# The last body's gate projection by column groups, and its Laplacian's neighbour sums as tensor products

## The chip, the cores and the metric

The kernel is one program on one core of a Trainium2 chip. The metric is the device time of one execution in microseconds (us); shorter is better. PE is TensorE, DVE is VectorE, ACT is ScalarE, POOL is GpSimd, SP is SyncE.

## What is computed

The input `x` is 8 sequences of 512 tokens with 512 channels, in float32. Two blocks are added to it one after the other: a linear attention block, and a block that takes a reaction-diffusion step and sends each token to one of 8 experts.

```
x = x + _L0_attn_ref(_L0_cond_ref(x, itok_B_0_30, L0_cond_weights), ...)
x = x + _L0_ffn_ref(_L0_cond2_ref(x, condB_zX[:, None], condB_zY[:, None], condB_zR[:, None], 1, 1), ...)
```

The attention block projects four mixtures of each token and the one before (V, K, R and a gate that goes through gelu), runs a recurrence over chunks, normalises each head, multiplies by the gate and projects the result. Between the blocks stands the step on the 512 x 512 plane of each sequence:

```
lap_x = (yp_x[:, :, :-2] - 2.0 * y + yp_x[:, :, 2:]) / (dx * dx)
lap_y = (yp_y[:, :-2, :] - 2.0 * y + yp_y[:, 2:, :]) / (dy * dy)
du_dt = zX[:, :, None] * lap_x + zY[:, :, None] * lap_y + zR[:, :, None] * y * (1.0 - y)
```

with reflected edges. A router then picks the expert with the largest logit for each token, up to 512 tokens an expert, and each expert is a two-layer perceptron whose output is scaled by the router's weight.

## The kernel before

Every engine has its own instruction stream, written out by hand, and semaphores tie the streams together. An engine works strictly in its stream's order: an instruction that waits holds up all that stands behind it.

`attention_bodies` writes ten bodies, one for each step `b` from 0 to 9, and batch `b` runs through three of them. In `body(b)` PE does the projections V, K, R of batch b, the output product of batch b-1, the gate projection of batch b, and the recurrence of batch b over four chunks of 128 tokens. The Laplacian and the routing of a batch come two bodies after its attention, woven between the projections. The last body that has a batch of its own is b = 7; b = 8 and b = 9 are the tail. In them the order differs: `is_last` and `is_before_last` pick out batches 7 and 6. The Laplacian of batch 6 is done on DVE between the chunks of body 7 (`laplacian(b - 1, c)`), that of batch 7 in body 8 (`laplacian_row`, `laplacian_sum`), with the vertical neighbours added up on PE there (`vertical`). Behind the tail come the experts.

A projection multiplies in three passes (`split_product`: high by high, low by high, high by low part) and loops over the four input tiles `tt` outermost, with the four output groups `m` inside, each in its own PSUM bank of `LOW` (banks 0 to 3; `HIGH` is banks 4 to 7). So all four groups end together. `between_g` puts the transposes of batch b-2's `du` and its router logits in between.

A chunk `c` on PE is: `scores`, `k_transpose`, `from_scores` of the chunk before, then in the bodies before the last a tile of the next batch's conditioning product and in the last body `keep_at_work(16)`, which multiplies ones by ones into a bank that nobody reads; then `variance` of the chunk before, `state_product` and `from_state`. On DVE it is four masks (`att`) with `k_decay` after the first, `state_step` (which waits for `state_product`), `normalize` of the chunk before (which waits for ACT's `deviation`, which waits for `variance`), and in the last body one row tile of batch 6's Laplacian:

```
dve.tensor_tensor(lhr[:, 1:D - 1], y[:, 0:D - 2], y[:, 2:D], ALU.add).then_inc(s_lap, 1)
dve.tensor_scalar(lhr[:, 0:D:D - 1], y[:, 1:D - 1:D - 3], 2.0, None, ALU.mult).then_inc(s_lap, 1)
dve.tensor_tensor(lqr, lqr, y, ALU.mult).then_inc(s_lap, 1)
```

and three more with a scalar each, in `laplacian_sums`. The tiles: `lqr` starts as ACT's linear factor of y, `lhr` takes the horizontal neighbours, `x1h` holds four row tiles of y with a halo tile on both sides, `zs` the coefficients zX, zY, zR per batch.

POOL multiplies the decayed receptance (`r_decay`) and issues the indirect transfers that write `du` rows into the experts' slots (`scatter`). In the tail the scatter of batch 7 and the loading of the first expert's rows behind it stand between the attention and the experts. `w_low` makes the low part of an expert's weights.

## Time and profile before

| | |
|---|---|
| median of 3 runs | 1026.33 us (1025.87 to 1027.24) |
| the profiled execution's own time | 1026.46 us |
| its span, first to last instruction | 1024.7 us |
| PE busy | 988.1 us, 96% of the span |
| DVE busy | 730.0 us, 71% |
| ACT busy | 518.4 us, 51% |
| POOL busy | 132.3 us, 13% |
| mean granted TensorE clock | 0.985 of full speed |
| last body's gate projection begins | 709.55 us |
| its first chunk's scores | 726.15 us |
| its last chunk's Laplacian tile ends | 767.4 us |
| output product of batch 7 begins | 775.53 us |
| first expert's first transpose | 820.84 us |

Times inside the span are counted from its start. The shares of busy time are means over the whole program; PE's 96% holds the multiplications of ones too. The stretch that the change touches is 709.5 to 823 us, a ninth of the span, and it is read from its own rows.

### The profile page before, as it was taken

Reading aid. Unit: us, or ns where it says so; the run is one execution under the profiler, and the core shown is the slowest. Engines: PE = TensorE matmul, PEld = TensorE weight load, DVE = VectorE, ACT = ScalarE, POOL = GpSimd, SP = SyncE. Lnnn points to the kernel's source line nnn. Section 1 sums busy time; section 2 is a strip of 40 time slices with the busy share of each in tenths; the row PEclk is TensorE's granted clock in tenths of the full one; section 3 lists DMA queues with packets and bytes.
Section 4 is the critical chain, followed back from the end, with each engine's and each line's share of the span. In section 5 each row is a group of like instructions: output and inputs, shape, how many; then the busy total and the mean of one; then the engine's idle time right before and its main releaser. Section 6 shows DMA issues by size and latency. Waiting matters only on the chain.

```text
span 1024.7 us, 18980 instructions
## 1 busy us (share of the span) xinstructions
PE 988.1 (96%) x7568; PEld 776.4 (76%) x7568; DVE 730.0 (71%) x1461; ACT 518.4 (51%) x843; POOL 132.3 (13%) x102
## 2 busy tenths in 40 slices
PE   8898999999999999999999999999989899999996
PEld 5685786688778868877886788688867778888884
DVE  3677853795879588778958895887699456474742
ACT  4774743573476338346734763483345244444421
POOL 0210010000300020011003000200201103241532
PEclk9899999999999999999999999999998899999998
DMA  9831004002300510130033005101603264858554
GB/s 304 347 130 64 2 1 144 2 1 95 133 2 1 171 58 1 57 140 34 1 103 126 2 1 184 45 0 42 247 24 144 84 225 92 257 101 249 124 91 53
DMA packets 38982, 99.38 MB, mean 97 GB/s; under 512 B 5890, under 2 KB 6146, under 8 KB 34802
## 3 DMA queue, kind: packets, MB, share of 16 engines
q1 hardware_dynamic: 29026, 70.37, 20.3%
q0 software_dynamic: 8864, 27.40, 10.2%
q8 instruction: 58, 0.95, 0.4%
q10 hardware_dynamic: 1008, 0.45, 0.2%
q14 instruction: 26, 0.21, 0.1%
HBM read 58.23 MB, written 35.78 MB: 92 GB/s over the span
## 4 chain that ended last, share of the span: by engine, by line
PE 78%; DVE 10%; DMA 6%; issue 2%; ACT 1%; SPq 1%; POOL 0%; POOLq 0%; DVEq 0%; ACTq 0%
PE bank L488 20%; PE bank L490 19%; PE bank L489 19%; PE bank L502 4%; DMA w_raw<-in_w 3%; PE bank L696 3%; PE bank L603 3%; PE bank L704 2%; PE bank L637 2%; PE bank L682 2%; DVE att L1444 2%; DMA b_sb<-in_b 2%; PE bank L561 1%; DMA att<-in_wproj 1%; PE bank L831 1%
## 5 line engine op out<-in xcount | busy, mean ns | idle before, releaser
L488 PE MATMUL bank<-mix_hi,p_hi 128*128 128x512 f32 x384 | 153.0, 399 | 0.0
L490 PE MATMUL bank<-mix_hi,p_lo 128*128 128x512 f32 x384 | 149.7, 390 | 0.0
L489 PE MATMUL bank<-mix_lo,p_hi 128*128 128x512 f32 x384 | 149.6, 390 | 0.0
L1715 POOL TENSOR_TENSOR rdec<-kr,rpow 128x512 f32<-128x512 f32 x24 | 31.5, 1325 | 592.5 <-PE bank L603 451.2
L1444 DVE TENSOR_TENSOR att<-bank,decay 128x512 f32<-128x512 f32 x128 | 81.3, 681 | 4.3 <-PE bank L696 4.3
L490 PEld LDWEIGHTS bank<-mix_hi,p_lo 128*128 128x128 f32 x384 | 72.1, 188 | 15.1
L488 PEld LDWEIGHTS bank<-mix_hi,p_hi 128*128 128x128 f32 x384 | 72.2, 188 | 13.4
L489 PEld LDWEIGHTS bank<-mix_lo,p_hi 128*128 128x128 f32 x384 | 72.3, 188 | 13.3
L962 ACT ACTIVATE mix_hi<-mixed_even 128x512 fp32r<-128x512 f32 x64 | 40.3, 630 | 79.5 <-DVE mixed_even L1276 54.1
L1763 POOL DMA_INDIRECT out_rows<-res,tok_i x32 | 60.6, 1892 | 143.8 <-DVE res L1677 136.4
L1276 DVE SCALAR_TENSOR_TENSOR mixed_even<-hs,maa_sb,mixed_even 128x512 f32<-128x512 f32 x64 | 47.9, 748 | 18.7 <-ACT mixed_even L948 18.3
L488 PE MATMUL bank<-p_hi,mix_hi 128*128 128x512 f32 x128 | 54.7, 427 | 5.4 <-DVE mix_lo L1282 5.4
L1282 DVE TENSOR_TENSOR mix_lo<-mixed_odd,mix_hi 128x512 fp32r<-128x512 f32 x64 | 45.6, 713 | 19.0 <-ACT mix_hi L962 19.0
L1472 DVE TENSOR_TENSOR w_lo<-w_raw,w_hi 128x2048 fp32r<-128x2048 f32 x16 | 36.6, 2290 | 29.0 <-ACT w_hi L938 22.6
L1181 ACT ACTIVATE sq<-bank 128x512 f32<-128x512 f32 x32 | 19.0, 594 | 72.2 <-PE bank L696 72.2
L1497 DVE SCALAR_TENSOR_TENSOR zt<-yc,lnwb,zt 128x128 f32<-128x128 f32 x128 | 55.3, 495 | 0.0
L1050 ACT ACTIVATE rdec<-bank 128x512 f32<-128x512 f32 x24 | 14.4, 599 | 79.5 <-PE bank L561 79.5
L502 PE MATMUL bank<-xw 128*128 128x512 f32 x112 | 53.4, 597 | 0.0
L948 ACT ACTIVATE mixed_even<-hs,maa_not 128x512 f32<-128x512 f32 x64 | 46.2, 721 | 12.4 <-DVE mix_lo L1282 12.1
L1668 DVE TENSOR_TENSOR ht_lo<-ht,ht_hi 128x512 fp32r<-128x512 f32 x32 | 22.2, 695 | 41.6 <-ACT ht_hi L1214 41.6
L488 PE MATMUL bank<-wo_hi,z_hi 128*128 128x512 f32 x128 | 51.1, 399 | 0.4 <-issue 0.4
L488 PE MATMUL bank<-xt_hi,w_hi 128*128 128x512 f32 x128 | 50.6, 396 | 0.5 <-DVE xt_lo L1662 0.5
(201 smaller groups left out, 2361.7 us busy)
## 6 DMA issues: line engine op xcount, KB each, us to landing
w_raw<-in_w SPq DMA_DIRECT2D x16, 1024.0 KB, 13.7
slots<-du POOLq DMA_DIRECT2D x8, 1032.0 KB
rows_sb<-slots SPq DMA_DIRECT2D x8, 1032.0 KB, 7.8
xw<-in_x SPq DMA_DIRECT2D x32, 256.0 KB, 3.1
xw<-in_wcond SPq DMA_DIRECT2D x32, 256.0 KB, 3.6
x1h<-in_x SPq DMA_DIRECT2D x8, 1024.0 KB, 4.8
out_rows<-x1h SPq DMA_DIRECT2D x8, 1024.0 KB
x1h<-x1h SPq DMA_DIRECT2D x16, 224.0 KB
```

What stands on the lines that cost most here:

```text
L488: pe.matmul(dst, lhs_hi, rhs_hi, start=start, stop=False)
L489: pe.matmul(dst, lhs_hi, rhs_lo, start=False, stop=False)
L490: return pe.matmul(dst, lhs_lo, rhs_hi, start=False, stop=stop)
L502: last = pe.matmul(dst[:], xw[:, 0, r, ms], xw[:, 1, r, :], start=False, stop=r == KT - 1)
L948: act.activation(mixed[t % 2][:], hs[:, tt, 1:T + 1], ACT.Copy, scale=maa_not[:, p, tt:tt + 1]).then_inc(s_scaled, 1)
L962: act.activation(mix_hi[:, t % RING, :], mixed[t % 2][:], ACT.Copy).then_inc(s_mhi, 1)
L1276: dve.scalar_tensor_tensor(m, hs[:, tt, 0:T], maa_sb[:, p, tt:tt + 1], m, ALU.mult, ALU.add).then_inc(s_mixed, 1)
L1282: dve.tensor_tensor(mix_lo[:, t % RING, :], mixed[t % 2][:], mix_hi[:, t % RING, :].bitcast(F32), ALU.subtract).then_inc(s_mix, 1)
L1444: dve.tensor_tensor(att[:, i, :], HIGH[i][:], decay[:, i, :, :].rearrange("p h q -> p (h q)"), ALU.mult).then_inc(s_mask, 1)
L1472: dve.tensor_tensor(w_lo[:, e, w, :, :], w_raw[:, e, w, :, :], w_hi[:, e, w, :, :].bitcast(F32), ALU.subtract).then_inc(s_wlo, 1)
L1497: dve.scalar_tensor_tensor(z_chunk(zt, c)[:, g], yc[:, c % 2, g * P:(g + 1) * P].rearrange("p (q r) -> p r q", r=KT), lnwb[:, 1, g:g + 1], ...
L1763: pool.indirect_dma_start(out, bass.IndirectOffsetOnAxis(tok_i[:, e, r:r + 1], 0), res[:, e, r, :], None, compute_op=ALU.add).then_inc(s_a ...
```

## The change

In body 7 the gate projection is taken apart into its four output groups (`gate_group`). Group 0 stands where the projection began, then the transposes and logits of batch 5 with group 1 among them; groups 2 and 3 stand inside chunk 0, behind `scores` and `k_transpose`. ACT evaluates gelu on each group as it ends (`gate_evac`). The transposes and logits of batch 5 use other banks.

The Laplacian of batch 6 takes its four neighbours from PE: `neighbours` multiplies the row tiles by `diag`, two diagonal matrices with zX and zY of batch 6 on the diagonal, into bank 3, in five multiplications. DVE keeps the product with y and one addition. The filler `keep_at_work` in the four chunks is gone. `deviation` and `normalize` of chunk 2 stand in chunk 3 instead of in body 8, `z_high` of chunk 1 goes ahead of `deviation` of chunk 3, `w_low` of the first expert's first weights stands behind the last Laplacian sum, no longer behind the router of batch 7, and the small `memset` moves into chunk 0.

```diff
@@ transpose_bank, logit_bank @@
+            if is_last(b + 2):
+                return (LOW[0], LOW[2])[k % 2]
...
+            def gate_group(b, m):
+
+                dst = (LOW[3], LOW[3], LOW[3], LOW[0])[m]
+                if m == 0:
+                    pe.wait_ge(s_pev, b.at(16, 4 * PG_))
+                elif m < KT - 1:
+                    pe.wait_ge(s_pev, b.at(16, 4 * PG_ + m))
+                ms = slice(m * P, (m + 1) * P)
+                for tt in range(KT):
+                    pe.wait_ge(s_mix, b.at(16, 4 * PG_ + tt + 1))
+                    ins = split_product(dst[:], p_hi[:, PG_, tt, ms], p_lo[:, PG_, tt, ms], mix_hi[:, tt, :],
+                                        mix_lo[:, tt, :], tt == 0, tt == KT - 1)
+                ins.then_inc(s_proj, 1)
...
+            def neighbours(b, n):
+
+                r = LAP_ORDER[n]
+                dst, y = LOW[3], x1h[:, r + 1, :]
+                if n == 0:
+                    pe.wait_ge(s_diag, 2)
+                    pe.wait_ge(s_x1, b.at(4, 4))
+                    pe.wait_ge(s_halo, b.at(96, 96))
+                    pe.wait_ge(s_pev, (b + 1).at(16, 16))
+                else:
+                    pe.wait_ge(s_lap, b.at(20, 5 * n))
+                pe.matmul(dst[:], diag[:, 1, :], x1h[:, r, :], start=True, stop=False, skip_group_check=True)
+                pe.matmul(dst[:], diag[:, 1, :], x1h[:, r + 2, :], start=False, stop=False, skip_group_check=True)
+                pe.matmul(dst[:, 1:D], diag[:, 0, :], y[:, 0:D - 1], start=False, stop=False, skip_group_check=True)
+                pe.matmul(dst[:, 0:D - 1], diag[:, 0, :], y[:, 1:D], start=False, stop=False, skip_group_check=True)
+                pe.matmul(dst[:, 0:D:D - 1], diag[:, 0, :], y[:, 1:D - 1:D - 3], start=False, stop=True,
+                          skip_group_check=True).then_inc(s_near, 1)
...
-                if b.exists():
+                if b.exists() and not is_last(b):
                     project(b, PG_, LOW, free_g, between_g)
+                elif b.exists():
+                    gate_group(b, 0)
+                    du_transpose(b - 2, 0)
+                    du_transpose(b - 2, 1)
+                    logits(b - 2, 0)
+                    du_transpose(b - 2, 2)
+                    logits(b - 2, 1)
+                    du_transpose(b - 2, 3)
+                    gate_group(b, 1)
+                    logits(b - 2, 2)
+                    logits(b - 2, 3)
...
-                    else:
-                        pe.wait_ge(s_pev, b.at(16, 16))
-                        keep_at_work(16)
+                    elif c == 0:
+                        gate_group(b, 2)
+                        gate_group(b, 3)
                     if c == 0 and (b - 2).exists():
                         prefix(b - 2)
+                    if is_last(b):
+                        neighbours(b - 1, c)
                     if c > 0:
                         variance(b, c - 1)
                         state_ready(b, c)
...
                 else:
-                    keep_at_work(8)
+                    neighbours(b - 1, KT - 1)
                 variance(b, KT - 2)
                 from_scores(b, KT - 1)
...
             def laplacian(b, n):
-                laplacian_terms(b, n)
-                laplacian_sums(b, n)
+
+                r = LAP_ORDER[n]
+                lqr = lq_of(b)[:, n % 2, :]
+                dve.wait_ge(s_lq, b.at(4, n + 1))
+                dve.tensor_tensor(lqr, lqr, x1h[:, r + 1, :], ALU.mult).then_inc(s_lap, 4)
+                dve.wait_ge(s_lap, b.at(20, 5 * n + 4))
+                dve.wait_ge(s_near, n + 1)
+                dve.tensor_tensor(du_of(b)[:, r, 0:D], LOW[3][:], lqr, ALU.add).then_inc(s_lap, 1)
...
+                if is_last(b):
+                    for a in range(2):
+                        dve.tensor_scalar(diag[:, a, :], ident, zs[:, a, B - 2:B - 1], None, ALU.mult).then_inc(s_diag, 1)
...
                     for n in range(KT):
                         laplacian_sum(b - 1, n)
+                    w_low(Step(0, 0), 0, 0)
                 if is_last(b - 2):
                     router(b - 2, 0)
                     router(b - 2, 1)
-                    dve.wait_ge(s_pv, 16 * B)
-                    w_low(Step(0, 0), 0, 0)
...
+                    if c == KT - 1 and is_last(b):
+                        normalize(b, KT - 2)
                     if is_last(b):
                         laplacian(b - 1, c)
```

The order of the streams at three places. First PE in chunk 1 of body 7, from the transposes of K (into bank 2) to the product of the state with the decayed receptance; `sq,cst` is the variance, `v_sb,kdec` the state product. Before:

```order
L650 MATMUL bank2<-cst,kr 128x128 [waits s_st]
L696 MATMUL bank0<-att,v_sb 32x128 [waits s_mask,s_pev]
L716 MATMUL bank3<-ones 128x128 [waits s_pev]
L716 MATMUL bank3<-ones 128x128 x15
L704 MATMUL bank0<-sq,cst 128x512 [waits s_sq]
L659 MATMUL bank2<-v_sb,kdec 32x32 [waits s_rdec,s_kdec,s_st,s_rt]
L682 MATMUL bank1<-rdec,state 32x128 x16
```

And in the changed kernel, at the same place:

```order
L695 MATMUL bank2<-cst,kr 128x128 [waits s_st]
L743 MATMUL bank0<-att,v_sb 32x128 [waits s_mask,s_pev]
L613 MATMUL bank3<-x1h,diag 128x512 [waits s_lap]
L614 MATMUL bank3<-x1h,diag 128x512
L615 MATMUL bank3<-x1h,diag 128x511
L616 MATMUL bank3<-x1h,diag 128x511
L617 MATMUL bank3<-x1h,diag 128x2
L751 MATMUL bank0<-sq,cst 128x512 [waits s_sq]
L704 MATMUL bank2<-v_sb,kdec 32x32 [waits s_rdec,s_kdec,s_st,s_rt]
L729 MATMUL bank1<-rdec,state 32x128 x16
```

The five products with `diag` stand where the filler stood, ahead of the variance and the state product, and the first of them waits for DVE's Laplacian tile of the chunk before, which reads bank 3.

Second, DVE at the end of chunk 3 of body 7, from the last masks (`att`) to the output product's low part `z_lo`. Before:

```order
L1444 TENSOR_TENSOR att<-bank7,decay 128x512 [waits s_pv,s_sc]
L1306 TENSOR_TENSOR xw<-x1h 128x510
L1307 TENSOR_SCALAR xw<-x1h 128x2
L1309 TENSOR_TENSOR hs<-hs,x1h 128x512 [waits s_lq]
L1317 SCALAR_TENSOR_TENSOR hs<-xw,zs,hs 128x512 [waits s_lap]
L1319 SCALAR_TENSOR_TENSOR hs<-x1h,zs,hs 128x512 [waits s_lap]
L1322 SCALAR_TENSOR_TENSOR xw<-x1h,zs,hs 128x512 [waits s_up_row]
L1485 TENSOR_TENSOR z_lo<-zt,z_hi 128x16x32 [waits s_zhi]
L1492 SCALAR_TENSOR_TENSOR yc<-yc,lnwb,sq 128x128 [waits s_sd]
```

And now:

```order
L1524 TENSOR_TENSOR att<-bank7,decay 128x512 [waits s_pv,s_sc]
L1572 SCALAR_TENSOR_TENSOR yc<-yc,lnwb,sq 128x128 [waits s_sd]
L1572 SCALAR_TENSOR_TENSOR yc<-yc,lnwb,sq 128x128 x3
L1577 SCALAR_TENSOR_TENSOR zt<-yc,lnwb,zt 128x4x32 [waits s_nrm,s_pev]
L1577 SCALAR_TENSOR_TENSOR zt<-yc,lnwb,zt 128x4x32 [waits s_nrm] x3
L1374 TENSOR_TENSOR hs<-hs,x1h 128x512 [waits s_lq]
L1377 TENSOR_TENSOR xw<-bank3,hs 128x512 [waits s_near,s_lap]
L1565 TENSOR_TENSOR z_lo<-zt,z_hi 128x16x32 [waits s_zhi] x2
```

Six instructions of the Laplacian tile have become two, the second reads bank 3, and the normalisation of chunk 2 now stands ahead of the tile.

Third, DVE in the tail. Before, at the end of the router of batch 7 (its slots, and `trash`, are its last rows) and behind it:

```order
L1434 TENSOR_TENSOR slot_i<-rs,trash 128x4 [waits s_rt]
L1435 TENSOR_SCALAR du<-trash 128x4
L1436 COPY du<-rs 128x4
L1438 TENSOR_SCALAR trash<-trash 128x4 [waits s_rt]
L1472 TENSOR_TENSOR w_lo<-w_raw,w_hi 128x2048 [waits s_whi,s_pv]
L1472 TENSOR_TENSOR w_lo<-w_raw,w_hi 128x2048 [waits s_whi,s_scat]
L1472 TENSOR_TENSOR w_lo<-w_raw,w_hi 128x2048 [waits s_whi]
```

Now, between the last Laplacian sums and the first rows of that router:

```order
L1423 SCALAR_TENSOR_TENSOR du<-bank4,zs,du 128x512 [waits s_lv,s_lap]
L1423 SCALAR_TENSOR_TENSOR du<-bank5,zs,du 128x512 [waits s_lv,s_lap]
L1552 TENSOR_TENSOR w_lo<-w_raw,w_hi 128x2048 [waits s_whi]
L1457 TENSOR_TENSOR lg<-bank4,rb_sb 128x32 [waits s_log]
L1460 TENSOR_REDUCE rs<-lg 128x4 [waits s_rt]
```

One of the low weight products has moved from behind the router to ahead of it.

## Rows read from the trace of the kernel before

**Rows 1.** Timeline of PE, last body's gate projection and first chunk (start, length)
```profile
709.55 0.39 PE L488 MATMUL bank<-mix_hi,p_hi 128*128 128x512 f32 x1
...
710.23 0.39 PE L488 MATMUL bank<-mix_hi,p_hi 128*128 128x512 f32 x1
...
726.15 1.51 PE L637 MATMUL bank<-kr 32*128 32x128 f32 x32
...
728.09 3.74 PE L716 MATMUL bank<-ones 128*128 128x128 f32 x32
...
732.10 0.46 PE L659 MATMUL bank<-v_sb,kdec 128*32 128x32 f32 x32
```

**Rows 2.** Timeline of DVE, first chunk and start of the second
```profile
733.34 0.28 DVE L1460 COPY state<-bank 128x128 f32<-128x128 f32 x1
...
737.67 0.69 DVE L1306 TENSOR_TENSOR xw<-x1h 128x510 f32<-128x510 f32 x1
...
741.32 0.68 DVE L1444 TENSOR_TENSOR att<-bank,decay 128x512 f32<-128x512 f32 x1
...
744.62 1.33 DVE L1466 TENSOR_TENSOR st_decayed<-state,wpow 128x128 f32<-128x128 f32 x1
```

**Rows 3.** Windows by chunk of the last body: busy time of each engine, clock, DMA
```profile
741.30:752.00 10.70, 9.08 (x166) 7.54 (x166) 10.56 (x23) 2.84 (x6) 3.34 (x4) 1.00 0.21 78
...
761.30:767.50 6.20, 3.40 (x34) 1.50 (x34) 6.05 (x11) 2.50 (x5) 0.00 (x0) 1.00 0.00 0
```

**Rows 4.** Timeline of PE, second chunk: variance, state product, filler of the third
```profile
739.84 1.02 PE L704 MATMUL bank<-sq,cst 128*128 128x512 f32 x2
742.74 0.61 PE L659 MATMUL bank<-v_sb,kdec 128*32 128x32 f32 x32 [1.89 <-DVE kdec L1450]
...
747.13 1.05 PE L716 MATMUL bank<-ones 128*128 128x128 f32 x7
```

**Rows 5.** Timeline of ACT, the same chunk: end of the deviation
```profile
741.62 0.63 ACT L1189 ACTIVATE sq<-sq 128x512 f32<-128x512 f32 x1
```

**Rows 6.** Timeline of POOL: the last decay of that body
```profile
744.54 1.26 POOL L1715 TENSOR_TENSOR rdec<-kr,rpow 128x512 f32<-128x512 f32 x1 [0.56 <-PE bank L682]
```

**Rows 7.** Timeline of DVE after the last chunk: normalisation and low parts
```profile
771.51 1.14 DVE L1492 SCALAR_TENSOR_TENSOR yc<-yc,lnwb,sq 128x128 f32<-128x128 f32 x4
...
773.95 1.48 DVE L1485 TENSOR_TENSOR z_lo<-zt,z_hi 128x512 fp32r<-128x512 f32 x2
```

**Rows 8.** The chain that ended last, in time: start, length, work
```profile
770.21 4.94 PE bank L603 x32
...
789.13 0.86 PE bank L578 x2
...
798.39 3.72 PE bank L603 x32
```

**Rows 9.** Timeline of PE: two matmuls of the last output product
```profile
775.53 0.76 PE L488 MATMUL bank<-wo_hi,z_hi 128*128 128x512 f32 x1 [0.39 <-issue]
...
779.40 0.40 PE L489 MATMUL bank<-wo_lo,z_hi 128*128 128x512 f32 x1
```

**Rows 10.** Windows of 4 us at the output product (clock is the third from last)
```profile
772.00:776.00 4.00, 3.61 (x19) 3.54 (x19) 3.84 (x13) 0.67 (x2) 0.00 (x0) 0.55 0.00 0
```

**Rows 11.** Timeline of DVE: last batch's residual, last sum, router, low weights
```profile
781.00 0.69 DVE L1351 TENSOR_TENSOR x1h<-bank,x1h 128x512 f32<-128x512 f32 x1
...
796.30 0.75 DVE L1343 SCALAR_TENSOR_TENSOR du<-bank,zs,du 128x512 f32<-128x512 f32 x1 [0.97 <-PE bank L579]
...
802.13 0.19 DVE L1377 TENSOR_TENSOR lg<-bank,rb_sb 128x32 f32<-128x32 f32 x1 [5.09 <-PE bank L603]
...
806.77 2.29 DVE L1472 TENSOR_TENSOR w_lo<-w_raw,w_hi 128x2048 fp32r<-128x2048 f32 x1
```

**Rows 12.** Timeline of POOL: the first of the last four scatters
```profile
807.74 2.15 POOL L1735 DMA_INDIRECT slots<-du,slot_i  x1 [19.89 <-ACT du L1059]
```

**Rows 13.** Line L1735 over the run: ns least/median/most, first and last start
```profile
L1735 POOL DMA_INDIRECT slots<-du,slot_i x28: 956/965/2154, 272.0 to 812.7; - x28
```

More of the change, by code:

```diff
@@ L139, in build @@
         slot_i = sb("slot_i", [P, 2, KT], I32)
+        diag = sb("diag", [P, 2, P])
         b1_sb = sb("b1_sb", [P, E, KT])
@@ L281, in build @@
         s_gscaled = sem("s_gscaled")
+        s_diag = sem("s_diag")
+        s_near = sem("s_near")
         s_rdec = sem("s_rdec")
@@ L557, in du_transpose @@
                     pe.wait_ge(s_dev, b.at(4, k - 1))
+                elif is_last(b + 2):
+                    pe.wait_ge(s_pev, (b + 2).at(16, 4 * PG_))
                 else:
@@ L597, in logits @@
                         pe.wait_ge(s_sd, (b + 1).at(4, 3))
-                    elif not is_last(b):
+                    elif not is_last(b) and not is_last(b + 2):
                         pe.wait_ge(s_x1, (b + 1).at(4, 3))
@@ L610, in prefix @@
                 pe.wait_ge(s_rt, b.at(NR, RT_COUNT))
-                if (b + 2).exists():
+                if is_last(b + 2):
+                    pe.wait_ge(s_rt, b.at(NR, RT_BANK))
+                elif (b + 2).exists():
                     pe.wait_ge(s_pev, (b + 2).at(16, 4 * PG_ + 2))
@@ L627, in scores @@
                                 pe.wait_ge(s_mask, b.at(16, 4 * (c - 1) + i + 1))
+                            elif is_last(b):
+                                pe.wait_ge(s_x1, (b - 1).at(4, i + 1))
                             elif (b - 2).exists() and i < 2:
@@ L643, in bank_of_state @@
                     wait(pe, s_st, b.at(5, (1, 3)[c - 1]))
+                elif is_last(b):
+                    pe.wait_ge(s_dev, (b - 2).at(4, 4))
                 else:
@@ L667, in bank_of_y @@
                     pe.wait_ge(s_rt, (b - 2).at(NR, RT_PREFIX))
+                elif is_last(b):
+                    pe.wait_ge(s_pev, b.at(16, 4 * PG_ + 4))
                 else:
@@ L1007, in proj_evac, with gate_evac @@
                     act.preload_act_table_set(EXP_LN)
+            def gate_evac(b, m, src):
+                act.wait_ge(s_proj, b.at(16, 4 * PG_ + m + 1))
+                act.activation(zt[:, m, :].rearrange("p (r q) -> p r q", r=KT),
+                               src[:].rearrange("p (q r) -> p r q", r=KT), ACT.Gelu).then_inc(s_pev, 1)
             def lap_factor(b, n):
@@ L1068, in body @@
                     mix_high(b, 4)
-                if before:
+                if before and now:
                     deviation(b - 1, KT - 2)
@@ L1083, in body @@
                     z_high(b - 1, 0)
+                if is_last(b - 1):
+                    z_high(b - 1, 1)
                 if now:
@@ L1096, in body @@
                     mix_high(b, 9)
+                if before and now:
+                    z_high(b - 1, 1)
                 if before:
-                    z_high(b - 1, 1)
+                    z_high(b - 1, 2)
                 if is_last(b - 1):
                     du_evac(b - 2)
-                if before:
-                    z_high(b - 1, 2)
                 if now:
@@ L1127, in body @@
                         p_high(4)
-                for r in range(2):
+                if is_last(b):
+                    act.preload_act_table_set(GELU)
+                    gate_evac(b, 0, LOW[3])
+                    du_evac(b - 2)
+                    for m in range(1, KT):
+                        gate_evac(b, m, LOW[0] if m == KT - 1 else LOW[3])
+                    act.preload_act_table_set(EXP_LN)
+                for r in range(2 if not is_last(b) else 0):
                     if lap:
@@ L1132, in body @@
                         cond_high(b + 1, r)
-                if now:
+                if now and not is_last(b):
                     proj_evac(b, PG_, LOW)
@@ L1174, in body @@
                     if c == KT - 1:
+                        if is_last(b):
+                            deviation(b, KT - 2)
                         squares(b, c)
@@ L1513, in body @@
                     z_low(b - 1, 0)
+                if before and now:
                     normalize(b - 1, KT - 2)
@@ L1621, in body @@
                             mixed_low(b + 1, 3)
+                    if c == 0 and is_last(b):
+                        dve.wait_ge(s_proj, 16 * B)
+                        dve.memset(du_alt[:, :, META_TOKEN + 1:EW], 0.0).then_inc(s_init, 1)
                     if c == 0 and last:
                         router(b - 2, 1)
+                    if c == KT - 1 and is_last(b):
+                        normalize(b, KT - 2)
                     if is_last(b):
```

9 lines of the change are left out of this document (2 added, 7 removed).

## The prediction, made before the changed kernel was run

> **What bounds the kernel now.** I read the shares of busy time first, in the table above: PE 96% of the span, DVE 71%. That mean hides the last body, where PE multiplies ones to stay busy. So I went to the windows by chunk and to the timelines of PE and DVE there. From 741.3 to 752.0 DVE works for 10.56 of 10.70 us; in the last chunk PE is busy for only 3.40 of 6.20 us [rows 3]. Chunk stage of body 7: DVE is the bound. One round there is the four masks, the state step, a normalisation and a Laplacian tile.
>
> Behind it the bound changes hands. The output product of batch 7 begins at 775.53 [rows 9], directly after DVE's last low parts, which begin at 773.95 and take 1.48 us [rows 7]; the logits on PE end almost at the same moment, at 775.15 [rows 8]. From there PE, and then the router, scatter and load that lie in line, set the time of the first expert. After that all moves as a block. So the change is worth what it moves at three points: the start of the output product, the end of the last Laplacian sum (796.30 [rows 11]), and the end of the last scatter.
>
> **The gate projection.** Three matmuls take 0.68 us (709.55 to 710.23 [rows 1]), so a group of twelve takes 2.7 us. Two groups move behind the scores, which then begin 5.4 us sooner, at about 720.7 and not 726.15 [rows 1]. The work itself is the same: with groups 2 and 3 behind the scores, PE is at 728.1 where it was before (728.09 [rows 1]). There the filler and the small prefix product stood, 4.0 us until the state product at 732.10. Now the prefix stands there (about 0.4 us) in the shadow of gelu on the last group, and then the neighbour products.
>
> **The neighbour products.** The trace has the same kind of matmul: an identity by a float32 tile of 512 columns takes 0.86 us for its pair of instructions [rows 8]. Four of them and one of two columns (0.2 us, by the short logits matmuls at 0.1 to 0.15 us each [rows 8]) make 3.64 us. In chunk 0 they begin near 728.9 and end at 732.5, so the state product is 0.4 us later than before on PE. DVE, done with its masks by 728, waits for it and makes its state step at about 733.0, where before it came at 733.34 [rows 2]. Of the 5.4 us, 0.3 us arrive. Two edits cost nothing on this path: gelu of the first two groups runs on ACT while PE multiplies on, and the diagonals are two short DVE instructions ahead of a wait for the residual's load. SP waits for the last gate group before it loads the first experts' weights, so these start 2.7 us later; ACT first reads them in chunk 2, some 25 us on, which covers it.
>
> **The rounds.** From the state step to the Laplacian tile DVE needs 4.33 us as before (733.34 to 737.67 [rows 2]), which holds the second half of batch 5's router. The tile took 3.65 us (737.67 to 741.32). Now it is one product of 0.69 us and one addition from PSUM, priced by a mask at 0.68 us: 1.37 us [rows 2]. Tile 0 ends at about 738.8, 2.5 us sooner.
>
> But the next neighbour products wait for exactly that tile, since there is one bank for them, and variance and state product are queued behind them on PE. One round is then: hand-over 0.1, neighbour products 3.64, from the start of the variance to the end of the deviation 2.41 (739.84 [rows 4] to 742.25 [rows 5]), hand-over 0.05, normalisation 2.44 (771.51 to 773.95 [rows 7]), tile 1.37: 10.0 us. DVE's masks (3 us) lie inside it. Before, a round took 10.7 and 9.3 us with all six instructions. The tile's saving of 2.3 us a round is turned into a wait for PE.
>
> In the first of these rounds POOL's decay of 1.26 us [rows 6] falls on the normalisation. Before, it fell on a small state instruction, which took 1.33 us [rows 2], no less than the decay itself. I take 1.3 us for it, with 0 and 1.6 as bounds. The tiles end at 738.8, 750.1, 760.1 and, as the normalisation of chunk 2 now goes ahead of it, 770.1. Before they ended at 741.3, 752.0, 761.3 and 767.5 [rows 3]. After the last, two low parts (1.48) and then, as before, 4.02 us from the start of the last normalisation to the output product (771.51 to 775.53 [rows 7, 9]): 770.1 + 1.5 + 4.0 = 775.6. On PE the transposes of batch 6 follow the tile (2.0 us of the 2.7 from 767.5 to the logits at 770.21 [rows 8]; the rest was a wait for ACT, which is free now, and is a bound), and then 32 logits matmuls: 772.1 + 3.7 = 775.8, with 3.72 us by the same matmuls later in the line [rows 8]. **The start of the output product stays where it was**, 775.7 against 775.53: +0.2 us. By the bounds of the parts (POOL 0 to 1.6, half a us each on the three rounds) it lies between 773.0 and 777.5.
>
> **The clock.** In the window 772 to 776 the granted clock averages 0.55, so it is at the lower of its two levels, 1.2 GHz, for most of it [rows 10]. The logits then need 4.94 us, not 3.72 [rows 8], and the output product runs at half speed from 775.53 until about 779.40, where the matmul row is 0.40 us and no longer 0.76 [rows 9]. That costs 3.9 / 2 = 1.9 us, against the full level of 2.4 GHz. What went before: from 761.3 on PE was busy 3.40 of 6.20 us, then came transposes, then 5 us of logits matmuls of 8 columns. In the changed kernel the neighbour products fill PE until about 764 and the logits phase is shorter, so I expect the full level at the output product. The product then ends 1.9 - 0.2 = 1.7 us sooner. The DVE side gains less: the residuals begin at 781.00 [rows 11], behind the router, whose first half still waits for the logits; only the prefix inside the output product comes about 1 us sooner. The vertical sums also need the halo rows, sent after the third residual. Between 1.0 and 1.7 us I take **1.3 us** at the last sum.
>
> **The low weights.** The first scatter of batch 7 took 2.15 us [rows 12]; the median of 28 of its kind is 0.965 us [rows 13]. DVE's low weight product ran from 806.77 for 2.29 us [rows 11], across its start at 807.74. Moved ahead of the router it lies in a wait of 5.09 us for the logits [rows 11], which covers its 2.29 us; without that cover it would cost these. The scatter is in the line to the first expert, so **1.2 us** are gained. The Trainium skill (GPSIMD Engine Reference, section 1, Specifications) says that POOL shares its SBUF interfaces with VectorE, with contention where DVE has two SBUF inputs; that is this product's form.
>
> **Sum.** 0 (start) - 1.3 - 1.2 = -2.5 us against the profiled execution's 1026.46 us, which is 0.13 above the median: 1023.9 us. A change of 0.2% (2.05 us) is about what a measurement of this kernel can tell from none.
>
> **The rivals.**
> - *The clock dips again at the output product* (22%). The logits are still short matmuls that follow a wait. Then the 1.3 us are not gained: 1025.2.
> - *The clock dips once among the chunks* (8%). PE's other work in a round is 4.4 us (742.74 to 747.13 [rows 4]), a little less in chunk 0, so with the filler gone it waits nearly 3 us before tile 0 ends and over 2 before tile 1. For it speaks that a fall came after a thin stretch; against it that PE waited 1.89 us there before at full clock [rows 4]. Half speed for one set of neighbour products adds up to 3.6 us, half of it by my estimate: 1025.7.
> - *The other side: the filler was needed* (6%). If the clock stays low through the rounds, each set with its variance costs 4.5 us more. It decides from 4.6 us on (2.5 lost and 2.1 beyond), one round at the lower level; two rounds give 1032.9. Against it: the neighbour products are dense.
> - *The scatter is not shortened* (8%): the long one was the first of its group for another reason. 1025.1.
> - *The rounds are shorter* (14%): POOL's decay misses the normalisation (-1.3) and the tail gains its full 1.7: 1022.3.
>
> The Trainium skill (TensorE: Matmul & The Clock Gate, Part 1) says that throttled is the default state and that activity releases it, which speaks against taking the filler out. By that rule the third rival is the result, 1033; by the row the clock held through waits of 1.89 us in the same chunks, and the sum stays 1023.9.
>
> **The numbers.** My forecast has 42%, and its own range is 1023.0 to 1025.0. The range 1022.0 to 1026.8 takes in all cases but the other side and the far bounds of the start. Faster by over 0.2%, below 1024.3: most of the forecast (36%), the shorter rounds (14%) and a little of the others: 0.52. Slower by over 0.2%: 0.07. Within: 0.41.
>
> **What would show it.** Scores at 720.7, and a state step that waits on PE until 733.0. Neighbour products of 3.6 us that begin right after each tile. Tiles ending near 738.8, 750.1, 760.1 and 770.1, with DVE idle in each round. Full clock at the output product. A first scatter under 1.1 us. I am wrong if the matmuls with the diagonals take other than 0.86 us, if the clock falls elsewhere, or if the output product begins outside 775 to 776.5.

## The result, and the profile after

The changed kernel takes 1031.88 us (median of 20 runs, 1026.44 to 1037.20); the kernel before, run beside it, 1026.24 us (20 runs, 1024.35 to 1028.55). The ratio is 1.0049, 95% interval 1.0035 to 1.0062: slower by half a per cent. The forecast was 1023.9 us, and faster more likely than not. The spread is a result too: 11 us after, 4 us before. It goes with the clock: of the twenty executions of the changed kernel the fastest, 1026.44 us, has a mean granted clock of 0.986, and the four at 1034.2 us and above have 0.975 or 0.976.

The profiled execution took 1035.56 us, its span 1033.8 us, mean granted clock 0.976 of full speed (before 0.985). Its gate projection begins at 708.33 us and not at 709.55 [rows 1], so where two profiles are compared in this stretch, the start of each counts. First the timeline of PE in the chunks of the last body (start, length, instruction, and in brackets how long PE had been idle before it and what ended that):

```profile
721.25 1.17 PE L680 MATMUL bank<-kr 32*128 32x128 f32 x32
...
729.28 1.10 PE L613 MATMUL bank<-x1h,diag 128*128 128x512 f32 x2 [0.43 <-ACT zt L1072]
730.21 1.02 PE L614 MATMUL bank<-x1h,diag 128*128 128x512 f32 x2
...
732.99 0.46 PE L704 MATMUL bank<-v_sb,kdec 128*32 128x32 f32 x32
...
739.32 2.08 PE L613 MATMUL bank<-x1h,diag 128*128 128x512 f32 x2 [3.17 <-DVE xw L1377]
741.19 1.91 PE L614 MATMUL bank<-x1h,diag 128*128 128x512 f32 x2
...
746.02 1.10 PE L751 MATMUL bank<-sq,cst 128*128 128x512 f32 x2
...
753.48 1.13 PE L613 MATMUL bank<-x1h,diag 128*128 128x512 f32 x2 [2.26 <-DVE xw L1377]
...
763.66 1.13 PE L613 MATMUL bank<-x1h,diag 128*128 128x512 f32 x2 [0.89 <-DVE xw L1377]
...
770.85 1.13 PE L751 MATMUL bank<-sq,cst 128*128 128x512 f32 x2 [1.40 <-ACT yc L1259]
773.77 3.68 PE L582 MATMUL bank<-cst,xw 128*128 128x128 f32 x16 [1.80 <-DVE xw L1377]
777.24 6.84 PE L642 MATMUL bank<-rw_sb,kr 128*128 128x8 f32 x32
```

The scores come at 721.25 where they came at 726.15 [rows 1]. The first neighbour products take 732.99 - 729.28 = 3.7 us. The second set waits 3.17 us for DVE's tile, then the products follow each other after 1.7 to 1.9 us (the last after 1.3) and not after 0.86: 6.70 us until the variance at 746.02. The third and fourth follow shorter waits and run at the pace of the first. Before the transposes (L582) PE waits 1.40 and 1.80 us, the transposes take 3.68 us and the logits behind them 6.84, against 4.94 before and 3.72 where PE was at full speed [rows 8]. In the kernel before, the same two waits are 1.17 and 0.27 us, and the transposes take 1.97:

```profile
766.11 1.12 PE L704 MATMUL bank<-sq,cst 128*128 128x512 f32 x2 [1.17 <-ACT yc L1182]
767.51 1.97 PE L561 MATMUL bank<-cst,xw 128*128 128x128 f32 x16 [0.27 <-DVE xw L1322]
```

The windows of the same kernel (length; PE, PEld, DVE, ACT, POOL busy with counts; granted clock; DMA) say why:

```profile
736.00:740.00 4.00, 0.83 (x9) 0.50 (x2) 3.76 (x17) 1.08 (x2) 1.00 (x1) 0.83 1.05 388
740.00:744.00 4.00, 4.00 (x6) 1.59 (x5) 2.26 (x4) 0.00 (x0) 2.89 (x3) 0.50 0.86 318
744.00:748.00 4.00, 4.00 (x59) 1.94 (x62) 0.38 (x2) 0.81 (x2) 0.00 (x0) 0.82 0.19 71
...
772.00:776.00 4.00, 2.23 (x11) 2.23 (x12) 3.97 (x11) 2.65 (x5) 0.00 (x0) 0.59 0.30 70
776.00:780.00 4.00, 4.00 (x21) 4.00 (x19) 2.68 (x6) 2.09 (x4) 0.00 (x0) 0.50 0.46 195
```

PE is busy for 0.83 of 4 us while DVE finishes the router and tile 0, and the clock goes from 2.4 to 1.2 GHz; it is back within 744 to 748. It falls again at 772 to 776 and stays at the lower level through the transposes, the logits and the first matmuls of the output product, until about 789.8. That is some 17 us (a mean of 0.59 in the first window puts the fall at 772.7), where before it was 7 (772.4 to 779.4 [rows 9, 10]).

DVE's timeline shows what each step of the tiles became:

```profile
733.53 0.29 DVE L1540 COPY state<-bank 128x128 f32<-128x128 f32 x1 [5.00 <-PE bank L704]
...
738.58 0.69 DVE L1377 TENSOR_TENSOR xw<-bank,hs 128x512 f32<-128x512 f32 x1
...
747.59 0.29 DVE L1543 TENSOR_TENSOR state<-bank,st_decayed 128x128 f32<-128x128 f32 x1 [5.33 <-PE bank L704]
...
748.54 2.16 DVE L1572 SCALAR_TENSOR_TENSOR yc<-yc,lnwb,sq 128x128 f32<-128x128 f32 x4 [0.34 <-ACT sq L1266]
...
758.72 0.29 DVE L1543 TENSOR_TENSOR state<-bank,st_decayed 128x128 f32<-128x128 f32 x1 [2.31 <-PE bank L704]
...
769.86 1.14 DVE L1572 SCALAR_TENSOR_TENSOR yc<-yc,lnwb,sq 128x128 f32<-128x128 f32 x4 [3.87 <-ACT sq L1266]
...
773.03 0.69 DVE L1377 TENSOR_TENSOR xw<-bank,hs 128x512 f32<-128x512 f32 x1
...
805.46 0.75 DVE L1423 SCALAR_TENSOR_TENSOR du<-bank,zs,du 128x512 f32<-128x512 f32 x1 [0.97 <-PE bank L600]
```

DVE, which was busy for 10.56 of 10.70 us in a round [rows 3], now waits in each: 5.00, 5.33 and 2.31 us for PE's state product, and 3.87 us for ACT's deviation, which waits for PE's variance. The last sum is at 805.46, 9.2 us later than before [rows 11]. What came behind it as planned is the scatter, 0.96 us and not 2.15 [rows 12], on POOL:

```profile
817.67 0.96 POOL L1820 DMA_INDIRECT slots<-du,slot_i  x1 [22.24 <-ACT du L1125]
```

### The profile page after: what moved, and what is told of

Its sections match the earlier page's. It is cut to its first block, busy times and chain, and to the rows that moved or that the text cites. A ratio compares the mean times of both kernels' runs of the same rounds, so it can differ in the third digit from the quotient of the medians.

```text
span 1033.8 us, 18831 instructions
## 1 busy us (share of the span) xinstructions
PE 995.7 (96%) x7496; PEld 776.4 (75%) x7496; DVE 722.0 (70%) x1447; ACT 519.0 (50%) x843; POOL 130.6 (13%) x102
## 3 DMA queue, kind: packets, MB, share of 16 engines
q0 software_dynamic: 8864, 27.40, 10.2%
## 4 chain that ended last, share of the span: by engine, by line
PE 82%; DVE 8%; DMA 5%; ACT 2%; issue 2%; SPq 1%; POOL 0%; POOLq 0%; DVEq 0%; ACTq 0%
PE bank L493 20%; PE bank L495 19%; PE bank L494 19%; PE bank L507 4%; PE bank L642 3%; PE bank L743 3%; PE bank L751 3%; PE bank L680 2%; PE bank L729 2%; DMA w_raw<-in_w 2%; DMA b_sb<-in_b 2%; PE bank L582 1%; PE bank L891 1%; DMA att<-in_wproj 1%; PE bank L695 1%
## 5 line engine op out<-in xcount | busy, mean ns | idle before, releaser
L1572 DVE SCALAR_TENSOR_TENSOR yc<-yc,lnwb,sq 128x128 f32<-128x128 f32 x128 | 39.5, 370 | 17.8 <-ACT sq L1266 17.8
L495 PE MATMUL bank<-wo_hi,z_lo 128*128 128x512 f32 x128 | 51.3, 401 | 0.0
L494 PE MATMUL bank<-p_lo,mix_hi 128*128 128x512 f32 x128 | 51.0, 398 | 0.0
## 6 DMA issues: line engine op xcount, KB each, us to landing
w_raw<-in_w SPq DMA_DIRECT2D x16, 1024.0 KB, 13.6
```

Of the source, the lines that this page charges most:

```text
L494: pe.matmul(dst, lhs_hi, rhs_lo, start=False, stop=False)
L495: return pe.matmul(dst, lhs_lo, rhs_hi, start=False, stop=stop)
L1572: dve.scalar_tensor_tensor(y, y, lnwb[:, 0, g:g + 1], sq[:, c % 2, g * P:(g + 1) * P], ALU.mult, ALU.mult).then_inc(s_nrm, 1)
```

## The experiments

Eleven other kernels and the changed one again, each timed against the kernel before in its own group of runs. A ratio is to the kernel before; lines are each kernel's own.

**1. The filler back inside the chunks.** The changed kernel, with `keep_at_work` ahead of the neighbour products of chunks 1 to 3, into a bank that nobody reads.

```diff
                     if is_last(b):
+                        if c > 0:
+                            bank_of_y(b, c)
+                            keep_at_work((0, 12, 8)[c], LOW[c % 2])
                         neighbours(b - 1, c)
...
+                    keep_at_work(3, LOW[2])
                     neighbours(b - 1, KT - 1)
```

> The changed kernel with products of ones put back into PE's waits between the chunks (12, 8 and 3 of them, in banks that are free there), ahead of the neighbour products. Theory A (PE's waits with no filler let the clock fall, and the neighbour products then run at the lower level): no half-speed neighbour products, the rounds end near 738.8, 750, 760 and 770, and the time falls by about 3 us against the changed kernel, to 1028 to 1029, with the dip at the transposes and logits left. Rival B (the clock falls whatever PE multiplies, because the rounds are ordered differently): as the changed kernel, 1031 to 1032.

Measured: 1028.70 us (1024.94 to 1035.04), ratio 1.0025 (1.0007 to 1.0044). Every window from 736 to 768 has clock 1.00 and the second set of products starts every 0.86 us, but the fall before the transposes remains, and this execution took 1035.04 us:

```profile
768.00:772.00 4.00, 1.53 (x4) 0.71 (x5) 3.97 (x11) 3.48 (x7) 0.00 (x0) 0.84 0.00 0
772.00:776.00 4.00, 4.00 (x22) 4.00 (x20) 3.80 (x11) 2.49 (x5) 0.00 (x0) 0.50 0.75 264
```

So the stretch in chunk 1 is at most one cause of several. The intervals of this ratio and the changed kernel's overlap; that the stretch does cost is shown by experiments 2 and 3.

**2. Filler ahead of the last variance and of the transposes too.** As 1, and

```diff
                 elif is_last(b - 1):
+                    keep_at_work(5, LOW[2])
                     variance(b - 1, KT - 1)
+                    keep_at_work(7, LOW[2])
                     for k in range(KT):
                         du_transpose(b - 2, k)
```

> The changed kernel with products of ones in all its waits from chunk 1 to the transposes of batch 6: the 12, 8 and 3 of the earlier run, and 5 and 7 ahead of the last variance and of the transposes. Theory A (thin stretches of PE let the clock fall; the long dip at the transposes begins because PE waited there): the transposes run at full clock, the dip is at most 7 us and not 14, and the time falls by 2 to 3 us against the run with filler in the chunks alone, to 1025.5 to 1026.5. Rival B2 (the logits products of 8 columns alone bring the long dip): no change, 1028 to 1029.

Measured: 1025.80 us (1024.41 to 1028.97), ratio 0.9995 (0.9984 to 1.0007). PE's timeline: transposes and logits at full speed, the output product 7.8 us sooner than in the changed kernel.

```profile
770.86 1.97 PE L582 MATMUL bank<-cst,xw 128*128 128x128 f32 x16 [0.26 <-DVE xw L1383]
772.66 3.64 PE L642 MATMUL bank<-rw_sb,kr 128*128 128x8 f32 x32
776.16 0.73 PE L493 MATMUL bank<-wo_hi,z_hi 128*128 128x512 f32 x1
```

One dip is left, behind the logits:

```profile
772.00:776.00 4.00, 4.00 (x39) 4.00 (x37) 3.75 (x11) 2.25 (x5) 0.00 (x0) 1.00 0.64 246
776.00:780.00 4.00, 4.00 (x15) 3.37 (x15) 2.48 (x17) 1.30 (x3) 0.00 (x0) 0.57 0.00 0
```

This is the forecast's kernel with its clock, except at the output product. Its tiles end at 739.3, 750.5, 760.7 and 770.8: the rounds are 11.2, 10.2 and 10.1 us, as worked out (11.3, 10, 10). The loss against before is gone; a gain is not there.

**3. Only the filler of 2's second part.** The changed kernel with the 5 and the 7 alone.

> The changed kernel with products of ones only in PE's two waits ahead of the last variance (5) and of the transposes of batch 6 (7), and none between the chunks. Theory A (each wait lets the clock fall by itself, and the two costs add up: 3.1 us in the chunks and 2.9 behind them by the two earlier runs): the long dip at the transposes goes, the dips in the chunks stay, 1028.5 to 1029. Rival: the dips in the chunks bring the later one on, and filler behind them alone gains under 1 us, 1031.

Measured: 1029.82 us (1028.80 to 1031.15), ratio 1.0037 (1.0025 to 1.0049). The dip in the chunks is there (0.84, 0.50, 0.81 from 736 to 748), transposes and logits take 1.97 and 3.64 us. From the changed kernel (1.0049) to this one is 0.0012, and from this one to experiment 2 0.0042; by way of experiment 1 the two parts are 0.0030 and 0.0024. Their sum, 0.0054 or 5.5 us, is measured; how it divides is known only within these pairs, 2.5 to 4.3 us for the chunks and 1.2 to 3.1 us for the transposes. The time lies between the two expected, a little nearer to that of costs that simply add up.

**4. The kernel before, without its filler.**

```diff
-                    else:
-                        pe.wait_ge(s_pev, b.at(16, 16))
-                        keep_at_work(16)
...
-                else:
-                    keep_at_work(8)
```

> The kernel before without the products of ones between the chunks of the last body, and nothing else. Theory A: PE then waits 4 to 6 us a chunk, the clock falls there and all of PE's small products take longer; DVE stays the bound of a round, so 2 to 5 us slower than before, 1028 to 1031. Rival B: no change, 1026.

Measured: 1028.58 us (1027.95 to 1030.40), ratio 1.0022 (1.0013 to 1.0030). The clock is at its lower level in the chunks of the old kernel also: the variance of chunk 0 takes 2.08 us, not about 1.0 [rows 4], and the windows show it.

```profile
736.00:740.00 4.00, 2.25 (x6) 0.50 (x2) 3.89 (x8) 1.59 (x3) 3.13 (x3) 0.50 0.29 107
740.00:744.00 4.00, 3.54 (x84) 3.00 (x88) 3.96 (x10) 1.52 (x3) 2.23 (x3) 0.50 0.47 175
```

PE was not the bound there, so most is hidden, but 2.3 us come through. The filler was worth that by itself.

**5. The scales of chunk 2 where they stood before.** The changed kernel with `deviation` and `normalize` of chunk 2, and `z_high` of chunk 1, back in body 8.

```diff
-                        if is_last(b):
-                            deviation(b, KT - 2)
                         squares(b, c)
...
-                    if c == KT - 1 and is_last(b):
-                        normalize(b, KT - 2)
```

> The changed kernel with the deviation, normalisation and high parts of chunk 2 where the kernel before has them, behind the last Laplacian tile. Theory E (putting the normalisation ahead of the tile holds the tile, and with it the transposes and logits, for the variance): the last tile ends some 5 us earlier in its round, the output product begins 1 to 2 us earlier, and PE's wait before the transposes shrinks, so the long dip is shorter: 1028 to 1030. Rival: the time stays at 1031 to 1032, as the scales must be made anyway before the output product.

Measured: 1029.64 us (1028.12 to 1031.71), ratio 1.0031 (1.0018 to 1.0044). The last tile comes only 4.7 us after the third, PE waits 1.21 us and no second time, and the transposes take 1.91 us, at full speed. The logits wait for ACT and take 5.08 us; the output product begins at 778.73. Moving the scales ahead of the tile did make the wait in which the clock fell; the rest of the loss, with dips at 736 to 744 and 748 to 756, is independent of it. The gain of 0.0018 by itself is not clear of the intervals.

**6. The gate groups alone.** The changed kernel with the Laplacian on DVE as before and the filler back in chunks 1 to 3.

```diff
-                    if is_last(b):
-                        neighbours(b - 1, c)
+                    if is_last(b) and c > 0:
+                        keep_at_work(16)
...
-                dve.tensor_tensor(lqr, lqr, x1h[:, r + 1, :], ALU.mult).then_inc(s_lap, 4)
-                dve.tensor_tensor(du_of(b)[:, r, 0:D], LOW[3][:], lqr, ALU.add).then_inc(s_lap, 1)
+                laplacian_terms(b, n)
+                laplacian_sums(b, n)
```

> The changed kernel with the Laplacian of batch 6 whole on DVE again and the filler back in chunks 1 to 3: gate groups, the moved scales and the low weights alone. Theory C (the groups' 5.4 us were lost behind the neighbour products): the state product of chunk 0 comes at about 728.6 and the state step with it, DVE's four rounds start 4.5 us sooner and take what they took before: 1021 to 1023. Rival: below 1 us of gain, 1025 to 1026, as the router and the last scales take it back.

Measured: 1023.07 us (1020.53 to 1029.85), ratio 0.9974 (0.9953 to 0.9995). DVE's first state step, which waits 5.00 us for PE in the changed kernel, waits 0.77 us here. It comes 19.4 us after the start of the gate projection (707.72), where before it came 23.8 us after it [rows 1, 2], so 4.4 us sooner (the 16 multiplications of chunk 0 are gone as well):

```profile
727.10 0.29 DVE L1539 COPY state<-bank 128x128 f32<-128x128 f32 x1 [0.77 <-PE bank L704]
```

Even so the long fall before the transposes is in its profile (PE waits 2.71 us, transposes 3.67, logits 6.83 us).

**7. The neighbour products with the gate projection whole.** The changed kernel with `project(b, PG_, ...)` and its old banks.

```diff
-                    gate_group(b, 0)
+                    project(b, PG_, LOW, free_g, between_g)
...
-                    elif c == 0:
-                        gate_group(b, 2)
-                        gate_group(b, 3)
```

> The changed kernel with the gate projection whole in its old place and its old banks; the neighbour products, moved scales and moved low weights stay, the filler stays out. If the groups bring next to nothing while the neighbour products stand ahead of the state product (0.3 us by the forecast's working), this is as the changed kernel, 1031 to 1032.5. Rival: with the neighbour products at once behind the first scores, DVE's masks cover half of them, the state step comes at about 732.5 as before, and PE's waits are shorter: 1028 to 1030.

Measured: 1035.79 us (1030.95 to 1038.43), ratio 1.0084 (1.0064 to 1.0104). This is above both expectations. The state product comes at 737.50, 26.5 us after the start of the gate projection (711.02), against 24.7 us in the changed kernel's first profile and 23.0 in its second (experiment 12). The groups are therefore worth more beside the neighbour products than was expected, 3.6 us by the ratios here and 2.3 by that of experiment 12, whose interval overlaps. Of the two large parts of the change, each with the moved scales and low weights, the groups gain 2.7 us without the neighbour products (and with filler), and the neighbour products lose 8.6 without the groups (and without filler); together they lose 5.0.

**8. The low weights alone.** The kernel before with only `w_low` moved.

```diff
                         laplacian_sum(b - 1, n)
+                    w_low(Step(0, 0), 0, 0)
...
-                    dve.wait_ge(s_pv, 16 * B)
-                    w_low(Step(0, 0), 0, 0)
```

> The kernel before with the first low weight product moved ahead of the last router, and nothing else. If that product kept the first of the last four scatters at 2.15 us, the scatter takes under 1.1 us and the kernel is 1.2 us faster, 1025.0. Rival: another cause, no change, 1026.2.

Measured: 1026.02 us (1025.07 to 1027.57), ratio 0.9993 (0.9984 to 1.0002). The scatter is short, POOL's timeline:

```profile
809.05 0.95 POOL L1734 DMA_INDIRECT slots<-du,slot_i  x1 [21.49 <-ACT du L1059]
```

But it begins 1.3 us later than before, and PE's timeline says why:

```profile
798.11 5.30 PE L603 MATMUL bank<-rw_sb,kr 128*128 128x8 f32 x32 [0.45 <-ACT kr L1050]
```

These are the last batch's logits, 3.72 us in [rows 8]. Over the fourteen profiled executions of this study they take 3.71 us in eight and 4.43 to 5.30 us in six, and the changed kernel is in both groups. That DVE's product lengthened the scatter is shown; that 1.2 us arrive at the end is not separable from none in the times.

**9. The neighbour products behind the state product.** The changed kernel, with the products one place later in PE's stream: the wait for the tile no longer stands ahead of the variance and the state product. In chunk 3 the variance goes ahead of the products in the same way.

```diff
-                    if is_last(b):
-                        neighbours(b - 1, c)
                     if c > 0:
                         variance(b, c - 1)
                         state_ready(b, c)
                     state_product(b, c)
                     if c > 0:
                         from_state(b, c)
+                    if is_last(b):
+                        neighbours(b - 1, c)
```

> The changed kernel with the neighbour products behind the variance, the state product and the state's output, so that these no longer stand behind a wait for the Laplacian tile. Theory C (the one bank and the place in PE's order turned the tile's saving into a wait): rounds of 7.5 to 8.3 us in place of 10 to 14, the output product begins 6 to 10 us earlier than in the changed kernel's forecast, and the time is 1016 to 1021, as PE has no long wait in the rounds and the clock holds there. Rival D (the clock alone is the cause): within 2 us of the changed kernel with the filler back, 1026 to 1029.

Measured: 1021.19 us (1018.49 to 1026.90), ratio 0.9950 (0.9932 to 0.9967): 10 us less than the changed kernel and 5 less than before. No filler. PE waits at most 1.21 us at a time in the chunks and every window from 736 to 768 has clock 1.00. PE's timeline, round 1 and the end:

```profile
735.82 1.12 PE L751 MATMUL bank<-sq,cst 128*128 128x512 f32 x2 [1.21 <-ACT yc L1259]
...
738.27 1.12 PE L613 MATMUL bank<-x1h,diag 128*128 128x512 f32 x2
...
763.42 1.91 PE L582 MATMUL bank<-cst,xw 128*128 128x128 f32 x16
766.12 3.93 PE L642 MATMUL bank<-rw_sb,kr 128*128 128x8 f32 x32 [0.79 <-ACT kr L1116]
769.90 0.77 PE L493 MATMUL bank<-wo_hi,z_hi 128*128 128x512 f32 x1
```

The tiles end at 734.8, 743.8, 753.0 and 762.0, rounds of 9 us, longer than the 7.5 to 8.3 expected. The state step comes at 728.16, 19.4 us after the start of the gate projection (708.79): here the groups' gain arrives. The clock in the chunks is 1.00 in experiment 2 as well, at 0.9995 (0.9984 to 1.0007), so the 4.6 us between the two are not the clock's: they are the order's, or in part the time of the filler itself.

**10. The next scores ahead of them.** As 9, and `scores(b, c + 1)` ahead of `neighbours(b - 1, c)` (and no longer at the head of the next chunk), so that DVE's next masks have their input.

```diff
                     if is_last(b):
+                        scores(b, c + 1)
                         neighbours(b - 1, c)
```

> The run with the neighbour products behind the state's output, and now the next chunk's scores ahead of them too. Theory C: DVE waited 1.2 and 1.5 us for masks behind the neighbour products there; with the scores ahead these go, and the time falls by 1 to 2.5 us, to 1019 to 1020.5. Rival: the neighbour products then end later, the tile's addition waits for them by as much, and nothing is gained: 1021.

Measured: 1019.33 us (1018.23 to 1023.57), ratio 0.9946 (0.9924 to 0.9968). Its median is the lowest of the study; from experiment 9 the intervals don't separate it. DVE still waits for PE:

```profile
744.22 0.69 DVE L1527 TENSOR_TENSOR att<-bank,decay 128x512 f32<-128x512 f32 x1 [0.82 <-PE bank L743]
...
752.76 0.69 DVE L1380 TENSOR_TENSOR xw<-bank,hs 128x512 f32<-128x512 f32 x1 [1.76 <-PE bank L617]
```

The waits for the masks, 1.16 and 1.45 us in experiment 9, fall to 0.82 and 0.35, but the tile's addition, which waited 0.65 us there, waits 1.76: as the rival has it.

**11. That with filler at the logits.** As 10, and 5 multiplications ahead of the last variance and 4 between transposes and logits.

```diff
+                    keep_at_work(5, LOW[2])
                     variance(b - 1, KT - 1)
                     for k in range(KT):
                         du_transpose(b - 2, k)
+                    keep_at_work(4, HIGH[2])
```

> The run with the scores ahead of the neighbour products, and products of ones in PE's last two waits before the logits of batch 6 (5 ahead of the last variance, 4 behind the transposes). Theory A: the dip at the logits comes later or not at all and the output product runs at full clock: 0.5 to 1.5 us less, 1018 to 1018.8. Rival: the 32 logits matmuls alone are thin enough for the dip, 1019.3 or a little more.

Measured: 1020.33 us (1016.80 to 1023.71), ratio 0.9943 (0.9924 to 0.9961), the same as 10 and above the 1018 to 1018.8 expected, as the rival has it. PE has no wait from 759 to 772, and the clock falls all the same, in the logits:

```profile
764.00:768.00 4.00, 4.00 (x32) 3.94 (x31) 2.95 (x7) 2.16 (x5) 0.00 (x0) 0.84 0.04 18
768.00:772.00 4.00, 4.00 (x15) 3.42 (x14) 2.32 (x16) 0.72 (x2) 0.00 (x0) 0.50 0.01 4
```

**12. The changed kernel once more**, beside 7 and 11.

> The changed kernel once more, beside the others of this call: 1030 to 1033, with at least one stretch at the lower clock among the chunks or at the transposes.

Measured: 1031.72 us (1029.39 to 1035.97), ratio 1.0062 (1.0042 to 1.0082). Its profile, another execution of the same stream, took 1030.82 us. The second wait of PE, 2.26 us as in the first profile, is followed by the lower level here, where it was not there:

```profile
749.45 1.35 PE L613 MATMUL bank<-x1h,diag 128*128 128x512 f32 x2 [2.26 <-DVE xw L1377]
750.59 1.91 PE L614 MATMUL bank<-x1h,diag 128*128 128x512 f32 x2
752.29 1.69 PE L615 MATMUL bank<-x1h,diag 128*128 128x511 f32 x2
```

So which of the thin stretches costs, and for how long, differs from one execution to the next. It fits the spread of 11 us, and that the spread is 4.6 us with filler in all of them (experiment 2). The spread goes more with the waits ahead of the transposes than with the chunks: it is 10.1 us in experiment 1 and 9.3 in 6, which have such a wait (1.81 and 2.71 us) and filler in the chunks, and 2.4 and 3.6 us in 3 and 5, which have 0.27 us and none there and the dips in the chunks. Experiment 9, with 8.4 us and no wait there, does not fit, so what sets the spread stays open.

## Why the prediction was wrong

**The gate projection: held.** Scores at 721.25 (forecast 720.7) and the state step at 733.53 after a wait of 5.00 us on PE (733.0), but counted from the start of the gate projection both are late: 12.9 us for 11.2, and 25.2 for 23.5. The clock dips to 0.84 and 0.73 in 712 to 720, which no step had; 3.4 us at half speed cost the 1.7. In the second profile, without that dip, they are 11.3 and 23.6 us, and the step comes 0.2 us sooner than before: "Of the 5.4 us, 0.3 us arrive" is so there. Experiments 6 and 9 show where the rest went: with no neighbour products ahead of the state product the step comes 4.4 us sooner than before.

**The neighbour products and the rounds: held at full clock.** 3.7 us for 3.64. Tile 0 ends at 739.2 (738.8), in the second profile 29.3 us after the start of the gate projection, as forecast. Rounds 2 and 3 take 10.2 and 10.1 us (10.0). POOL's decay did fall on the normalisation, 2.16 us for 1.14, so +1.0 for 1.3. Tile 0 is sooner than before by 2.1 us, and the saving of the tiles, as forecast, turned into a wait for PE; experiments 9 and 10 show that it needn't have.

**The low weights: the mechanism held,** 0.96 us for 2.15. Its arrival is open (experiment 8).

**The clock: this step failed, in both halves.** First, "I expect the full level at the output product" (-1.3 us). The clock was at the lower level there in all fourteen profiles, with filler ahead of it too (experiments 2 and 11). So that term is zero, as in the first rival, or less: the product ran at half speed from 783.93 to 789.95 in the first profile, 6.0 us, and for 3.4 us in the second, where it had been 3.9 before. Second, the filler was taken out at no price. It was covered by an argument (PE had waited 1.89 us at full clock [rows 4]) about a shorter wait than the one that the change makes, 3.17 us, and nothing was put down for the waits ahead of the transposes, which grew from 1.17 and 0.27 us to 1.40 and 1.80, although the forecast had the tile 2.6 us later there. Filler in all these waits takes the loss away: 5.5 us (experiments 2 and 3). The second rival had the right place and 1.8 us for it; the products alone lost 6.70 - 3.64 = 3.1 us in this profile.

The sum by ratios, in us of 1026: forecast 0.9976; first rival +1.3; what filler in both places gives back +5.5 (experiment 2 against the changed kernel); makes 1.0043, measured 1.0049. Some 0.6 us stay open, which are what experiment 2 lies above the first rival; the dip in 712 to 720 (1.7 us in the changed kernel's first profile, and present in that of experiment 2) is one candidate, the last batch's logits (4.48 us in this profile) another, and it is within the intervals.

"The other side" had 6% and put 2.1 us or more at one round lost. The result lies on that side, but not by that one mechanism: it takes the dip in the chunks and the one at the transposes together. The Trainium skill (TensorE: Matmul & The Clock Gate, Part 1) has throttled as the default state, released by activity. By that rule the filler is work and not waste; the traces agree with its direction, with 0.50 in the window behind 0.83 us of work in 4, but not with the 1033 worked out beside it from two rounds at the lower level: in the two profiles of the changed kernel the neighbour products of all rounds lost 3.1 and 3.4 us together, less than the 4.5 of one round, and the transposes had the rest. That 1033 lies near the measured 1031.9 is therefore no sign that its working was right.

## What to carry over

When a change takes out filler or makes an engine wait, list every new stretch in which PE is idle, with its length, and price each at half speed for the dense work behind it; do it before the gains, since here 5.5 us of cost stood against a forecast gain of 2.5. Work that needs another engine's result goes behind the instructions that this engine is itself waiting for: one place later in the stream, the changed kernel is 5 us faster than the kernel before and not 5 slower, with no filler. How much of these 5 us the neighbour products bring is not shown: the groups without them gain 2.7 us (experiment 6), and the intervals overlap. If the run times of a kernel spread more than before, compare profiles of two executions before explaining the median from one.

## What the runs showed that was not expected

- Thirty-two float32 matmuls of 8 columns keep PE busy without a wait, and the clock falls in them or right behind them: 0.57 in the window behind 3.64 us of them (experiment 2), 0.84 and 0.50 in experiment 11. In these kernels being busy and holding the clock were not the same thing.
- The fall before the transposes lasted some 17 us (13.6 in the second profile, by the same reckoning), most of it filled by transposes (3.68 us) and logits (6.84 us). The one behind the same logits alone lasted 3.4 us (experiment 2, from the 0.57 of its window), and the one in chunk 1 6.8 us (from 0.83, 0.50 and 0.82), with 512-column products behind it.
- The same wait of 2.26 us came before products at full speed in one execution and at half speed in another of the same kernel.
